# Moving the FFN's residual sum and norm off VectorE, a four-head VectorE loop, and feature-first output products in a top-k attention tower

**Trace summary.** One profiled execution on the slowest core, in us unless ns is written; L12 is line 12 of the kernel. 1 busy time (PEld: TensorE's weight loads), 2 busy tenths in 40 slices (PEclk: granted clock), 3 DMA queues, 4 the chain that ended last, 5 costly groups with the idle time before them and its releaser, 6 DMA issues.

```text
span 2617.6 us, 48377 instructions
## 1 busy us (share of the span) xinstructions
PE 2123.3 (81%) x11818; PEld 1309.1 (50%) x11818; DVE 2320.6 (89%) x8836; ACT 1733.3 (66%) x3285; POOL 1937.9 (74%) x3034
## 2 busy tenths in 40 slices
PE   3673748888888888888888889888888888888886
PEld 1221315555555555555555555555555555555554
DVE  3662969999999999999999999999999999999993
ACT  2342427777777777677777777676777776777773
POOL 6721437887787878787888787878878787878883
PEclk9886869999999999899999999999999999999997
DMA  1000100000000000000000000000000000000000
GB/s 36 16 1 12 21 8 11 11 17 11 20 10 20 8 20 10 20 8 20 10 20 10 13 15 10 20 10 19 8 20 10 20 9 19 10 20 10 20 8 13
DMA packets 58269, 37.54 MB, mean 14 GB/s; under 512 B 37804, under 2 KB 48560, under 8 KB 58129
## 3 DMA queue, kind: packets, MB, share of 16 engines
q1 hardware_dynamic: 55285, 33.53, 5.6%
q0 software_dynamic: 2048, 2.10, 0.4%
q10 hardware_dynamic: 796, 0.58, 0.1%
HBM read 13.91 MB, written 2.10 MB: 6 GB/s over the span
## 4 chain that ended last, share of the span: by engine, by line
DVE 42%; PE 26%; issue 8%; ACT 4%; POOL 3%; SPq 2%; DMA 1%; DVEq 1%; POOLq 0%; ACTq 0%
DVE c_largest L1512 11%; DVE c_left L1510 10%; PE c_ps_o L1063 8%; PE c_ps_s L1044 6%; DVE c_left_lesser L1502 4%; DVE c_greater L1473 4%; DVE c_greater L1504 4%; DVE c_largest L1514 4%; DVE c_greater L1500 4%; PE c_ps_t L1051 3%; ACT c_scores L1230 2%; PE c_ps_f L1088 2%; ACT c_expT L1245 2%; PE c_ps_s L1031 1%; PE c_ps_f L1095 1%
## 5 line engine op out<-in xcount | busy, mean ns | idle before, releaser
L1063 PE MATMUL c_ps_o<-c_expT,c_vals 128*33 128x128 f32 x5120 | 671.3, 279 | 267.7 <-ACT c_expT L1245 263.7
L1063 PEld LDWEIGHTS c_ps_o<-c_expT,c_vals 128*33 128x33 f32 x5120 | 529.2, 112 | 549.5 <-ACT c_expT L1245 509.2
L1434 POOL TENSOR_TENSOR c_masked<-c_scores,c_masked 128x516 f32<-128x516 f32 x512 | 655.4, 1280 | 39.5 <-ACT c_masked L1235 30.5
L1235 ACT ACTIVATE c_masked<-c_scores,c_shift 128x516 f32<-128x516 f32 x512 | 370.8, 724 | 370.4 <-POOL c_shift L1427 366.9
L1044 PE MATMUL c_ps_s<-c_kT,c_qT 128*128 128x512 f32 x1024 | 553.8, 624 | 11.7 <-ACT c_kT L1207 9.2
L1510 DVE MATCH_REPLACE8 c_left<-c_largest,c_left 128x274 f32<-128x274 f32 x1024 | 434.2, 424 | 0.0
L1512 DVE MAX8 c_largest<-c_left 128x8 f32<-128x274 f32 x1024 | 432.2, 422 | 0.0
L1353 POOL TENSOR_TENSOR c_lesser<-c_both,c_greater 128x258 int32<-128x258 int32 x512 | 375.0, 732 | 55.8 <-DVE c_greater L1473 2.4
L1240 ACT ACTIVATE c_masked<-c_masked,c_shift 128x516 f32<-128x516 f32 x512 | 370.7, 724 | 43.9 <-POOL c_masked L1434 43.7
L1230 ACT ACTIVATE c_scores<-c_ps_s 128x512 f32<-128x512 f32 x512 | 300.2, 586 | 137.0 <-PE c_ps_s L1044 137.0
L1245 ACT ACTIVATE c_expT<-c_ps_t 128x640 f32<-128x640 f32 x512 | 357.6, 698 | 19.3 <-PE c_ps_t L1053 19.2
(11 more groups left out here) (181 smaller groups left out, 2816.9 us busy)
## 6 DMA issues: line engine op xcount, KB each, us to landing
c_x_in<-normedT SPq DMA_DIRECT2D x128, 128.0 KB
c_w_routed<-in_w_routed SPq DMA_DIRECT2D x64, 129.0 KB, 2.0
c_w_qk<-w_qk SPq DMA_DIRECT2D x128, 16.2 KB
c_vals<-mem_v SPq DMA_DIRECT2D x128, 0.5 KB
out<-c_result SPq DMA_DIRECT2D x16, 128.0 KB, 2.0
c_w_vm<-w_vm SPq DMA_DIRECT2D x64, 18.3 KB
e_w<-in_w_b SPq DMA_DIRECT2D x32, 32.5 KB, 1.8
hidden<-in_table,token_ids POOLq DMA_INDIRECT x64
```

Of the source, the lines that this page charges most:

```text
L1063: last = nc.tensor.matmul(ps_o[0:HV, j * P:(j + 1) * P], vals[u][:, c, :], expT[j % 2][:, c, :], start=(c == 0), stop=(c == T))
L1235: nc.scalar.activation(masked[j % 2][:, :], scores[u][:, j, :], ACT.Relu, scale=-STEEP, bias=shift[:, j, 1:2]).then_inc(dropped, 1)
L1434: nc.gpsimd.tensor_tensor(masked[j % 2][:, :], scores[u][:, j, :], masked[j % 2][:, :], ALU.subtract) \
```

**Old kernel.**

- time, median of 3: 2624.8 us (2624.76 to 2625.4)
- profiled execution, its time / its span: 2619.36 us / 2617.6 us
- DVE (VectorE) busy: 2320.6 us (89%)
- PE (TensorE matmul) busy: 2123.3 us (81%)
- POOL (GpSimd) busy: 1937.9 us (74%)
- ACT (ScalarE) busy: 1733.3 us (66%)
- chain that ended last, by engine: DVE 42%; PE 26%; issue 8%; ACT 4%; POOL 3%
- first and last MAX8 of line 1500 start at: 379.8 and 2566.0 us
- mean granted TensorE clock: 0.952 of full speed
- POOL normalise, line 1374: 623 ns, four per batch
- POOL sum of 128x256, line 1412: 726 ns

**Reference program.**

```python
# L1 attention (b=16, n=512, 8 heads of 32 features, m=4 memory slots)
scores = einsum('bhnd,bhsd->bhns', q, k) * hd ** (-0.5) * scale      # s = 516
scores = where(diag, neg, scores)
vk = top_k(scores, 32)[0][..., -1:]
scores = where(scores < vk, neg, scores)
out = einsum('bhns,bhsd->bhnd', softmax(scores), v)
h = h + out.reshape(b, n, 256) @ w_proj + b_proj
# L1 FFN on _layernorm(h): 64 -> 128, two routed layers, 128 -> 64
g = relu(flat @ Wi.T + bi)
for l in range(2):
    g = relu(shared_l(g) + routed_l(g) + g)
h = h + g @ Wo.T + bo
```

**Patch.**

- VectorE keeps only the top-k work and the reciprocals. Its loop body holds four heads (30 passes) where it held eight (14 passes), each still ended by the wait and the clearing of the chain semaphore. The reciprocals come at step 4 of a head where they came at step 8.
- The residual sum goes to GpSimd, after a ScalarE copy from PSUM. The mean and variance are taken by ScalarE with accumulating activations (four of 128x64 for the sums, four for the squares), with small GpSimd operations between; the normalisation itself goes from GpSimd to four ScalarE activations.
- The products with w_proj and w_outT now hold the weights still and give 64 features by 512 tokens; ScalarE adds the bias while it copies them to SBUF, and TensorE transposes them back to tokens first in four pieces. The bias products with a row of ones go.
- `heads` and `inv` hold four heads; FFN steps move by a tile or so.

```diff
-        heads, inv = sb("heads", [P, H, OW]), sb("inv", [P, H, T])
+        heads, inv = sb("heads", [P, H // 2, OW]), sb("inv", [P, H // 2, T])
         attended = sb("attended", [P, T, H * HD])
         attendedT = sb2("attendedT", [P, S])
         h, xn, result = (sb(name, [P, T, D]) for name in ("h", "xn", "result"))
-        stats, mean_var = sb("stats", [P, T, 6]), sb("mean_var", [P, T, 2])
-        var_eps, rstd = sb("var_eps", [P, T]), sb("rstd", [P, T])
+        sums, squares, neg_mean = sb("sums", [P, T]), sb("squares", [P, T]), sb("neg_mean", [P, T])
+        var_eps, rstd, shift_n = sb("var_eps", [P, T]), sb("rstd", [P, T]), sb("shift_n", [P, T])
+        yT, outT = sb("yT", [D, S]), sb("outT", [D, S])
...
-            def project_out(j):
-                nc.tensor.matmul(ps_rows[:, j, :], t["ones_row"][:, :], t["b_proj"][:, :], start=True, stop=False)
-                for c in range(2):
-                    last = nc.tensor.matmul(ps_rows[:, j, :], attendedT[c][:, j * P:(j + 1) * P], t["w_proj"][:, c, :],
-                                            start=False, stop=(c == 1))
+            def tokens_first(x):
+                for j in range(T):
+                    last = nc.tensor.transpose(ps_rows[:, j, :], x[:, j * P:(j + 1) * P], t["ident"][0:D, 0:D])
                 return last
...
-            def give_out(j):
-                nc.tensor.matmul(ps_rows[:, j, :], t["ones_row"][:, :], t["b_out"][:, :], start=True, stop=False)
-                return nc.tensor.matmul(ps_rows[:, j, :], g[2][:, j * P:(j + 1) * P], t["w_outT"][:, :],
-                                        start=False, stop=True)
-
             def ffn_step(f, at):
-                if at == (1, 3):
+                if at == (1, 2):
                     pe.wait_ge(aT_sb[0], f + 1)
                     pe.sem_inc(gate["pe"], 1)
                     turn_attended(f, 1)
-                elif at == (2, 1):
+                elif at == (2, 0):
                     pe.wait_ge(aT_sb[1], f + 1)
-                    project_out(0)
-                    project_out(1)
+                    for c in range(2):
+                        last = nc.tensor.matmul(ps_f[0:D, :], t["w_proj"][:, c, :], attendedT[c][:, :],
+                                                start=(c == 0), stop=(c == 1))
+                    last.then_inc(yT_ps, 1)
                 elif at == (2, 2):
-                    project_out(2)
-                    project_out(3).then_inc(y_ps, 1)
...
-                elif at == (6, 3):
+                elif at == (6, 2):
                     pe.wait_ge(g_sb, f * 3 + 3)
-                    give_out(0)
-                    give_out(1)
+                    nc.tensor.matmul(ps_f[0:D, :], t["w_outT"][:, :], g[2][:, :], start=True, stop=True) \
+                        .then_inc(outT_ps, 1)
                 elif at == (7, 0):
-                    give_out(2)
-                    give_out(3).then_inc(out_ps, 1)
+                    pe.wait_ge(outT_sb, f + 1)
+                    pe.sem_inc(gate["pe"], 1)
+                    tokens_first(outT).then_inc(out_ps, 1)
...
-                    last = nc.scalar.activation(heads[:, (hh - 1) % H, :], ps_v[:, 0:OW], ACT.Copy)
+                    last = nc.scalar.activation(heads[:, (hh - 1) % 4, :], ps_v[:, 0:OW], ACT.Copy)
...
-                if at == (2, 0):
+                if at == (1, 3):
                     copy_attendedT(f, 1)
-                elif at == (5, 0):
+                elif at == (2, 1):
+                    act.wait_ge(yT_ps, f + 1)
+                    nc.scalar.activation(yT[:, :], ps_f[0:D, :], ACT.Identity, bias=t["b_proj"][:, :]).then_inc(yT_sb, 1)
+                elif at == (2, 3):
+                    act.wait_ge(y_ps, f + 1)
+                    nc.scalar.activation(h[:, :, :], ps_rows, ACT.Copy).then_inc(y_sb, 1)
+                elif at == (3, 1):
+
+                    act.wait_ge(h_ready, f + 1)
+                    for j in range(T):
+                        last = nc.scalar.activation(xn[:, j, :], h[:, j, :], ACT.Copy, accum_out=sums[:, j:j + 1])
+                    last.then_inc(summed_up, 1)
+                elif at == (3, 3):
+                    act.wait_ge(mean_ready, f + 1)
+                    for j in range(T):
+                        last = nc.scalar.activation(xn[:, j, :], h[:, j, :], ACT.Square, bias=neg_mean[:, j:j + 1],
+                                                    accum_out=squares[:, j:j + 1])
+                    last.then_inc(squared, 1)
+                elif at == (4, 1):
+                    act.wait_ge(shift_ready, f + 1)
+                    for j in range(T):
+                        last = nc.scalar.activation(xn[:, j, :], h[:, j, :], ACT.Identity, scale=rstd[:, j:j + 1],
+                                                    bias=shift_n[:, j:j + 1])
+                    last.then_inc(xn_ready, 1)
+                elif at == (4, 3):
                     act.wait_ge(xT_ps, f + 1)
                     nc.scalar.activation(xT[0:D, :], ps_f[0:D, :], ACT.Copy).then_inc(xT_sb, 1)
...
+                elif at == (6, 3):
+                    act.wait_ge(outT_ps, f + 1)
+                    nc.scalar.activation(outT[:, :], ps_f[0:D, :], ACT.Identity, bias=t["b_out"][:, :]).then_inc(outT_sb, 1)
...
-                        if hh in (1, 5) and not first_batch:
-                            act.wait_ge(scaled[hh // 4], b)
+                        if hh == 5 or (hh == 1 and not first_batch):
+                            act.wait_ge(scaled, b * 2 + hh // 4)
...
-            def normalise(j):
-                return nc.gpsimd.tensor_scalar(xn[:, j, :], h[:, j, :], mean_var[:, j, 0:1], rstd[:, j:j + 1],
-                                               ALU.subtract, ALU.mult)
-
             def ffn_step(f, at):
-                if at == (1, 1):
+                if at == (1, 0):
                     scale_heads(f, 1, 0)
+                elif at == (1, 1):
+                    scale_heads(f, 1, 1)
                 elif at == (1, 2):
-                    scale_heads(f, 1, 1)
-                elif at == (2, 0):
                     pool.wait_ge(w_loaded, f * 16 * T + 16 * T)
                     pool.sem_inc(gate["pool"], 1)
                     add_shared(0)
+                elif at == (1, 3):
+                    add_shared(1)
+                elif at == (2, 0):
+                    add_shared(2)
                 elif at == (2, 1):
-                    add_shared(1)
-                elif at == (2, 2):
-                    add_shared(2)
-                elif at == (2, 3):
                     add_shared(3).then_inc(w_ready, 1)
-                elif at == (3, 3):
-                    pool.wait_ge(var_ready, f + 1)
+                elif at == (3, 0):
+                    pool.wait_ge(y_sb, f + 1)
                     pool.sem_inc(gate["pool"], 1)
-                    nc.gpsimd.tensor_scalar(var_eps[:, :], mean_var[:, :, 1], EPS, None, ALU.add).then_inc(eps_added, 1)
+                    nc.gpsimd.tensor_tensor(h[:, :, :], h[:, :, :], t["hidden"][:, bass.ds(f * T, T), :], ALU.add) \
+                        .then_inc(h_ready, 1)
+                elif at == (3, 2):
+                    pool.wait_ge(summed_up, f + 1)
+                    pool.sem_inc(gate["pool"], 1)
+                    nc.gpsimd.tensor_scalar(neg_mean[:, :], sums[:, :], -1.0 / D, None, ALU.mult).then_inc(mean_ready, 1)
                 elif at == (4, 0):
+                    pool.wait_ge(squared, f + 1)
+                    pool.sem_inc(gate["pool"], 1)
+                    nc.gpsimd.tensor_scalar(var_eps[:, :], squares[:, :], 1.0 / D, EPS, ALU.mult, ALU.add) \
+                        .then_inc(eps_added, 1)
                     pool.wait_ge(eps_added, f + 1)
                     pool.sem_inc(gate["pool"], 1)
                     nc.gpsimd.tensor_tensor(rstd[:, :], var_eps[:, :], t["minus_half"][:, 0:T], ALU.pow) \
                         .then_inc(rstd_ready, 1)
-                elif at == (4, 1):
                     pool.wait_ge(rstd_ready, f + 1)
                     pool.sem_inc(gate["pool"], 1)
-                    normalise(0)
-                    normalise(1)
-                elif at == (4, 2):
-                    normalise(2)
-                    normalise(3).then_inc(xn_ready, 1)
+                    nc.gpsimd.tensor_tensor(shift_n[:, :], neg_mean[:, :], rstd[:, :], ALU.mult).then_inc(shift_ready, 1)
...
-                if at == (5, 3):
+                if at == (5, 0):
                     scale_heads(b, 0, 0)
...
-            def add_hidden(f):
-                dve.wait_ge(y_ps, f + 1)
+            def invert_sums(n):
+
+                dve.wait_ge(v_copied, n + 1)
                 dve.sem_inc(gate["dve"], 1)
-                nc.vector.tensor_tensor(h[:, :, :], ps_rows, t["hidden"][:, bass.ds(f * T, T), :], ALU.add) \
-                    .then_inc(h_ready, 1)
-
-            def take_stats(f):
-                dve.wait_ge(h_ready, f + 1)
-                dve.sem_inc(gate["dve"], 1)
```

(105 more changed lines are left out.)

9 lines of the change are left out of this document (6 added, 3 removed).

**Effect.** Run time went down by 1.1%.

The changed kernel takes 2597.1 us (median of four, 2589.3 to 2598.8) against 2625.1 us; the ratio is 0.9887 with a 95% interval of 0.9867 to 0.9907. It is faster by 28 us. The profiled execution, the shortest of the four, took 2589.25 us, with a span of 2587.5 us.

The account below looks back on a forecast made before the run. VectorE was taken to bound the stage; -75 (projection wait, sum, statistics), -19 (restarts), +10 (reciprocals) and +3 (tail) gave -81, softened to about -70 us for new small waits: 2556 us, range 2525 to 2612.

Parts of the forecast that it names:

- the restart of the loop: VectorE's 29 back edges: at 0.5 us each a gain of 19 us, at 2.6 us a loss of 41; cheap likelier, 3 to 2.
- the sum: The prediction's total of terms: -75 -19 +10 +3 = -81 us, softened to about -70 for new small waits.
- plain loss (75 us): VectorE's wait for the projection plus sum and statistics: about 80 us over 16 batches, 5 in the tail, all removed.
- too idle to matter: ScalarE near 107 of 130 us per batch, GpSimd slightly less work than before; neither should set the pace.
- the way to the other side: Rival: restarts keep 2.6 us (+41), ScalarE and GpSimd chain gives the 75 back; near 2665 us; slower given 0.08.
- the loss at the restarts: Part of the rival: each of VectorE's 29 back edges still costs 2.6 us, 75 in all, a loss of 41 us.
- slightly less: GpSimd's total work after the change: slightly less than before, so it should not set the pace.
- ScalarE's work: Per batch three copies and twelve 64-column activations at 0.25 us each: about 4.5 us more, not setting the pace.
- the tail: The end of the stage: forecast to grow 2 to 3 us, entered in the sum as +3.
- the earlier reciprocals: VectorE's reciprocals, moved earlier: may wait some 5 to 10 us in all, entered in the sum as +10.

**Why the prediction was too large.**

The kernel was predicted at 2556 us, in a range of 2525 to 2612, and took 2597.1 us: the direction was right and the time within the range, but the gain was 28 us and not 69. A gain of 1.1% counts as the same at a mark of 2%, an outcome that was given 0.04. That the time lies within the range is in part luck: the restart of the loop gave more than forecast, and the new products, which had no term in the sum, gave more still.

**The main cause of the 28 us is the shorter loop, not the work taken off VectorE.** With VectorE's loop put back to eight heads and all the rest of the change kept, the kernel took 2628.0 us, level with the 2624.2 us before (ratio 1.0005, 0.9991 to 1.0018). The four-head loop is worth 31 us in this kernel (1.9 us per batch where TensorE's clock is the same, see below); moving the FFN off VectorE, with the new products, nets about nothing.

**The step that failed: VectorE's wait for the projection and its FFN work were counted as plain loss (75 us), and GpSimd and ScalarE as too idle to matter.** The trace of the changed kernel does show both gone from VectorE's queue, 47.1 us of waits and 16.8 us of work up to its last MAX8. But in their place the waits for scores that GpSimd has masked rose from 24.2 to 59.7 us, and the pair maxima (the first step of a tile on VectorE) and what stands around them took 23.5 us longer. This is the way to the other side that the prediction named, the pace passing to the chain through ScalarE and GpSimd, without the loss at the restarts that it joined to it. The four engines form a ring: VectorE's 32nd largest of a tile releases GpSimd's shift, ScalarE's drop of the scores below it, GpSimd's subtraction and its mask of the next head's tile, and VectorE takes that mask two tiles later. In the trace before, the masks of most tiles were ready only about 1.2 us before VectorE's pair. When VectorE stood for the projection this rose to 4.6 us, and the others got ahead. Busy shares of 74% (GpSimd) and 66% (ScalarE) told nothing of that slack.

What the wait was worth was tried on the kernel before: with the residual sum and statistics only moved a few steps later, so that the projection has landed, 47 us of waits went, 25.5 us came back as waits for masked scores, and the time fell by 27 us to 2596.7 us, no more and no less than the whole change gave. In that kernel the new wait begins at TensorE: ScalarE's copies of scores waited 175.7 us for it, against 135.6.

**TensorE's granted clock was left out, and it is a part of every price here.** In the traces TensorE runs at 2.4 GHz (full clock) or, in stretches of 3.4 us and more, at 1.2 GHz. In the changed kernel, batches without such a stretch took 134.4 us and batches with two of them 136.7 to 136.9 us, with the same instructions. Read from the traces (a batch runs from VectorE's first pair maximum to that of the next, and counts from the third on; the stage runs to the last MAX8):

| kernel | batches at 2.4 GHz throughout, us | stage time at 1.2 GHz, us |
|---|---|---|
| before | 137.0 to 137.2 (4 batches) | 75 |
| changed | 134.4 (3) | 65 |
| changed, loop of eight heads | 136.3 (1) | 113 |
| changed, products as before | 136.3 (2) | 140 |
| changed, ScalarE's norm work reduced to three activations | 132.4 (1) | 133 |
| changed, GpSimd's sum and norm steps left out | 133.1 to 133.2 (13) | 20 |
| before, sum and statistics moved | 134.6 (1) | 75 |

The 28 us are not a matter of the clock, which stood low about as long in both kernels. The moved sum shows what the pause of VectorE had hidden: at full clock 2.4 of the 3.0 us of wait per batch are gained, and the masked scores come late mainly in batches in which TensorE ran at 1.2 GHz just before (2.1 to 3.8 us of wait at one place, against 0.5). Why the clock falls more often in one kernel than in another was not tried.

**GpSimd's slightly smaller sum of work was no comfort, since the place of the work decides.** GpSimd's total fell from 1937.9 to 1936.2 us, as predicted ("slightly less"). But the residual sum and the norm's small operations now sit at heads 3 and 4, in front of the shift that the ring waits for, and VectorE no longer pauses there. With them left out (about 2.3 us per batch, 37 us in all) the kernel took 2558.2 us, 39 us less, and the waits fell to 30.8 us. At full clock that is 1.3 us per batch, 1.2 us of it one wait that is gone, the one before the second tile of head 5; the rest of the 39 us goes with a clock that stood low for 20 us instead of 65.

**ScalarE's work was sized about right, but it was not free.** It was put at 4.5 us per batch; ScalarE's busy time rose from 1733.3 to 1800.6 us, 4.2 us per batch. The single instructions are longer than the 0.25 us that was put (a scaling measured 434 ns, a square 333 ns, a plain copy 248 ns, and each accumulating one has a second instruction of 187 to 195 ns), but they overlap. With this work reduced to three activations the kernel took 2579.5 us, 18 us less, in two pairs of runs near 2572 and 2586 us; at full clock the one batch there is was 2.0 us shorter. On top of the lighter GpSimd it gave 11.5 us more (2546.7 us).

**The products were left out of the sum, and they carry 54 us.** The prediction gave them no term. With the old form put back, sum and norm still off VectorE, the kernel took 2651.5 us, and the waits for masked scores rose to 113.6 us. Without this part the change would have been slower by about 1% (ratio 1.0108). TensorE, busy about 120 of 140 us, is late at the head boundaries behind the products, and once VectorE no longer waits for the projection it waits for the scores instead. At full clock the old products cost 1.9 us per batch, by estimate 30 us in all; the rest goes with a clock that stood low for 140 us.

**The restart was judged rightly in kind and under-sized.** A cheap restart of VectorE's loop at a back edge was held likelier, at 0.5 us per edge, an estimate that stood on no row, and a gain of 19 us. The trace shows 5.4 us of gaps where there were 33.5 us, a gain of 28 us; with eight heads 14 gaps of 2.9 us return, 40.3 us in all. Counted in the trace, one pass has 583 instructions of VectorE's queue before, 570 in the changed kernel with eight heads, and 288 with four. The Trainium skill, "Runtime: NRT & Kernel Launch", section "Instruction fetch mechanics", says that an instruction memory of 512 instructions is filled in two halves and that a taken branch to a page outside it stalls. The traces agree, with gaps of 2.6 and 2.9 us at 583 and 570 instructions and at most 0.3 us at 288.

**The slower pair maxima were not foreseen.** The maximum of two SBUF tiles on VectorE went from 447 to 478 ns in the mean, and GpSimd's sum of the same halves from 653 to 705 ns. A pair that waits for the mask starts just when GpSimd starts its sum, and the two then run together more often (191 pairs lie by more than half of their time inside that sum in the changed kernel's trace, 44 before). The Trainium skill, "SBUF — State Buffer", section "Who interferes with whom", says that a VectorE instruction with two SBUF inputs contends with a GpSimd instruction that reads SBUF. The durations above agree. Contention was not taken away in a run of its own, so its share of the given-back time is read from the traces alone.

Two small terms came to nothing: the tail (the work behind the last MAX8), forecast 2 to 3 us longer, kept its length (45.5 and 44.9 us), and the earlier reciprocals, forecast to wait 5 to 10 us, waited 0.2 us outside the tail.

What stays open: the parts do not add up to separate prices. The short loop, the products, GpSimd's steps and the wait for the projection were each changed with the rest in place, and in a ring each is worth what the others leave it. The short loop alone and the new products alone were not tried in the kernel before. The full-clock prices rest on one to four batches in most kernels.

**What to carry to other kernels.**

Before a wait of the busiest engine is counted as a gain, find what else comes ready during it, and at which clock: here 25 of 47 us came back as another wait, mainly where TensorE ran at 1.2 GHz. In a ring of in-order queues a step is priced by the slack at its place and not by its engine's busy share; small GpSimd operations on an engine that was 75% busy cost 1.3 us per batch at full clock, by estimate 20 us, and 39 us in the measured time. Runs that differ by a few tens of us are compared batch by batch at the same granted clock before a cause is named. A loop body that shows "issue" gaps of 2 to 3 us at every back edge should be made shorter before work is moved off the engine, and a wait for a single operand should first be met by moving its use a few steps later, which here gave as much as the whole change.

**What the runs showed of the hardware that was not expected.**

- Twice as many back edges cost next to nothing: 33.5 us over 13 edges of a pass of 583 instructions, at most 5.4 us over 29 edges of a pass of 288, and 0.3 us with the same loop and the lighter GpSimd (its trace shows no other issue gap at an edge).
- Reading the accumulator of a ScalarE activation of 64 columns is an instruction of its own of 187 to 195 ns, nearly as long as the activation (248 ns); the two overlap, so that such pairs start every 0.24 us.
- The activation of 128x64 with a scale and a bias per partition took 434 ns, against 248 ns for the plain copy of the same size; four in a row start every 0.33 us.
- Within the one profiled execution of the changed kernel the batches take 134.4 us when TensorE keeps 2.4 GHz, and 134.5 to 136.9 us with one or two stretches of 3.4 us at 1.2 GHz, by where these fall. The kernel's four runs spread over 9.5 us (2589.3 to 2598.8); the kernel before spread over 1.4 us in four runs and over 10.9 us in thirteen others (2620.0 to 2630.9).
